# Output columns turned to rows by 32-partition block transposes on the vector engine, residual added by GpSimd

### Which function is being tuned?

```python
def agg(f):                                   # src, dst: 12500 edges, sorted by dst
    return f + jax.ops.segment_sum(f[src], dst, num_segments=N)

h   = jnp.maximum(_layernorm(x, axis=-1), 0.0)          # 50000 x 128
h   = agg(h)
h   = jnp.maximum(h @ w1 + b1, 0.0) @ w2 + b2           # 128 -> 512 -> 512
h   = jax.nn.elu(h)
h2  = agg(h)
out = x + (jnp.maximum(h2 @ w3 + b3, 0.0) @ w4 + b4)    # 512 -> 512 -> 128
```

### What does the change do?

TensorE's four transposes per tile go (all but those of the last two tiles). The vector engine turns `oT` instead, in `turn_out`, by four groups g of four instructions. Each takes 32 partitions of `oT` with 128 of their columns and writes them, transposed in blocks of 32x32, to 32 partitions of a new buffer `o_row`. Group 0 stands in chunk 1 between the minimum and the ELU, group 1 in chunk 2 ahead of the minimum, group 2 in chunk 2 between minimum and ELU, and group 3 in chunk 3 between minimum and ELU, where the vector engine's addition of the residual stood. GpSimd adds `o_row` to `x_res`, ahead of its last low part of the step. `oT` is free again when the last group is done, and the edge sums no longer share `HB` with the output.

```diff
+            def out_add(n, q):                      # GpSimd
+                pool.wait_ge(o_turned, n + 1)
+                pool.wait_ge(res_loaded[q], filled(n, q))
+                pool.tensor_tensor(x_res[:, q, :], x_res[:, q, :], o_row[:, :], ALU.add).then_inc(out_ready, 1)
...
+                if exists(i - 2) and i < T:
+                    out_add(i - 2, q)
                 if exists(i):
                     low_h2(i, 3, q)
...
             def bias_4(n):                          # ScalarE
                 act.wait_ge(l4_ps, KC * (n + 1))
-                wait(act, o_ps, n)
+                if isinstance(n, int) and n == T - 1:
+                    act.wait_ge(o_ps, 1)
+                else:
+                    wait(act, o_turned, n)
...
+            def turn_out(n, g):                     # vector engine
+                if g == 0:
+                    dve.wait_ge(oT_ready, n + 1)
+                    wait(dve, out_ready, n)
+                for f in range(4):
+                    last = dve.transpose(o_row[g * Q:(g + 1) * Q, :].rearrange("a (j f c) -> a j f c", j=SUB, f=4)[:, :, f, :],
+                                         oT[f * Q:(f + 1) * Q, :].rearrange("c (j g a) -> c j g a", j=SUB, g=4)[:, :, g, :])
+                if g == 3:
+                    last.then_inc(o_turned, 1)
...
+                    if c == 2 and exists(i - 2):
+                        turn_out(i - 2, 1)
                     if exists(i):
                         min_2(i, c)
+                    if c in (1, 2) and exists(i - 2):
+                        turn_out(i - 2, 2 * c - 2)
                     if c == 3:
                         if exists(i - 2):
-                            add_res(i - 2, q)
+                            turn_out(i - 2, 3)
                         edge_part(dve, general_case, edge_index, o + 1, q)
                     if exists(i):
                         elu_2(i, c)
...
             def transpose_out(n):                   # TensorE
                 pe.wait_ge(oT_ready, n + 1)
-                pe.wait_ge(e_sum_ready, min(n + E0 + 5, TE2) if isinstance(n, int) else n + E0 + 5)
+                if n == T - 2:
+                    pe.wait_ge(e_sum_ready, TE2)
...
-                    if c == 2 and exists(i - 2):
-                        transpose_out(i - 2)
                     if c == 3:
-                        newest = min(i, T + 1) - 2 if isinstance(i, int) else i - 2
-                        edge_part(pe, general_case, edge_product(newest), i + E0 + 3, 1 - q)
+                        edge_part(pe, general_case, edge_step, i + E0 + 3, 1 - q)
```

More of the change, by code:

```diff
@@ L99, in gnn_kernel @@
         oT = sb("oT", [P, ROWS])
+        o_row = sb("o_row", [P, ROWS])
         x_res = sb("x_res", [P, 2, SUB * D])
@@ L177, in gnn_kernel @@
         setup = sem("setup")
-        edge_tr, rows_stored, shifted = sem("edge_tr"), sem("rows_stored"), sem("shifted")
+        edge_tr, rows_stored = sem("edge_tr"), sem("rows_stored")
         rep_nat_ready, rep_tr, rep_ready = sem("rep_nat_ready"), sem("rep_tr"), sem("rep_ready")
@@ L210, in gnn_kernel @@
         l4_ps, oT_ready, o_ps, out_ready = sem("l4_ps"), sem("oT_ready"), sem("o_ps"), sem("out_ready")
+        o_turned = sem("o_turned")
         waited = sem("waited")
@@ L1299, in low_3 @@
                    .then_inc(a3_lo_ready, 1)
+            def turn_out(n, g):
[7 more added lines that the diff above has]
+                    last.then_inc(o_turned, 1)
             def add_res(n, q):
-                dve.wait_ge(o_ps, n + 1)
+                dve.wait_ge(o_ps, n - T + 3)
+                dve.wait_ge(out_ready, n)
                 dve.wait_ge(res_loaded[q], filled(n, q))
@@ L1449, in transpose_out @@
                 last.then_inc(o_ps, 1)
[L1451 to L1455, removed]
             def step(i, q):
```

### What does the profiler show before the change?

One profiled execution on the slowest core, in us unless ns is written; L12 is line 12 of the kernel. 1 busy time (PEld: TensorE's weight loads), 2 busy tenths in 40 slices (PEclk: granted clock), 3 DMA queues, 4 the chain that ended last, 5 costly groups with the idle time before them and its releaser, 6 DMA issues.

```text
span 3145.1 us, 54368 instructions
## 1 busy us (share of the span) xinstructions
PE 3043.8 (97%) x14319; PEld 2522.7 (80%) x14319; DVE 2150.3 (68%) x4558; ACT 2142.8 (68%) x3830; POOL 1471.0 (47%) x1294
## 2 busy tenths in 40 slices
PE   1899999999999999999999999999999999998998
PEld 1788888888888888888888888888888888886997
DVE  4566666766666666666666666667666666656887
ACT  2677777777777777777777777777777777763433
POOL 3334444444444444444444444444444444325776
PEclk9999999999999999999999999999999999998999
DMA  4245444544455444554445544455444554438886
GB/s 146 70 119 135 127 127 130 143 137 126 126 134 143 134 126 125 138 143 131 127 126 138 143 128 128 127 140 142 126 129 127 133 131 117 109 86 270 261 259 192
DMA packets 460329, 440.20 MB, mean 140 GB/s; under 512 B 39274, under 2 KB 341376, under 8 KB 460250
## 3 DMA queue, kind: packets, MB, share of 16 engines
q1 hardware_dynamic: 416580, 356.84, 40.7%
q0 software_dynamic: 39200, 76.39, 9.8%
q10 hardware_dynamic: 4470, 6.10, 0.6%
HBM read 215.00 MB, written 224.89 MB: 140 GB/s over the span
## 4 chain that ended last, share of the span: by engine, by line
PE 90%; POOL 3%; issue 3%; DMA 2%; DVE 1%; ACTq 0%; ACT 0%; SPq 0%; DVEq 0%; POOLq 0%
PE bank L1431 34%; PE bank L1419 34%; PE bank L1370 10%; PE bank L1440 8%; PE bank L1448 1%; POOL out L461 1%; DMA out<-x_res,out_all 1%; PE bank L607 1%; POOL z_out L446 1%; PE bank L597 1%; PE bank L1398 0%; DMA agg_table<-e_sum,rep_all 0%; DMA z_table<-z_out 0%; DMA z_out<-z_table,from_all 0%; DMA nat_i<-in_src 0%
## 5 line engine op out<-in xcount | busy, mean ns | idle before, releaser
L878 POOL TENSOR_TENSOR h_lo<-h,h_hi 128x512 fp32r<-128x512 f32 x392 | 507.8, 1295 | 1442.1 <-ACT h_hi L1025 1442.1
L1419 PE MATMUL bank<-a_hi,w_lo 128*128 128x512 f32 x1568 | 617.4, 394 | 0.0
L1431 PE MATMUL bank<-h_hi,w_lo 128*128 128x512 f32 x1568 | 616.8, 393 | 0.0
L1419 PE MATMUL bank<-a_hi,w_hi 128*128 128x512 f32 x1568 | 613.1, 391 | 0.9 <-DVE h L1287 0.9
L1419 PE MATMUL bank<-a_lo,w_hi 128*128 128x512 f32 x1568 | 613.6, 391 | 0.0
L1431 PE MATMUL bank<-h_lo,w_hi 128*128 128x512 f32 x1568 | 612.8, 391 | 0.0
L1431 PE MATMUL bank<-h_hi,w_hi 128*128 128x512 f32 x1568 | 611.2, 390 | 0.0
L1020 ACT ACTIVATE ex<-ex 128x512 f32<-128x512 f32 x392 | 247.8, 632 | 323.7 <-DVE ex L1280 323.7
L1025 ACT ACTIVATE h_hi<-h 128x512 fp32r<-128x512 f32 x392 | 248.1, 633 | 299.2 <-DVE h L1287 299.2
L1287 DVE SCALAR_TENSOR_TENSOR h<-ex,bank 128x512 f32<-128x512 f32 x392 | 269.3, 687 | 207.1 <-ACT ex L1020 206.2
L1280 DVE TENSOR_SCALAR ex<-bank 128x512 f32<-128x512 f32 x392 | 270.6, 690 | 180.1 <-ACT bank L1015 180.1
(11 more groups left out here) (167 smaller groups left out, 5666.0 us busy)
## 6 DMA issues: line engine op xcount, KB each, us to landing
z_table<-z_out SPq DMA_DIRECT2D x390, 256.0 KB, 4.2
own_table<-own SPq DMA_DIRECT2D x96, 320.0 KB, 2.2
x_in<-in_x SPq DMA_DIRECT2D x98, 256.0 KB, 4.5
agg_in<-agg_table SPq DMA_DIRECT2D x98, 256.0 KB, 3.7
hT_table<-h SPq DMA_DIRECT2D x392, 64.0 KB, 2.3
hT<-hT_table SPq DMA_DIRECT2D x98, 256.0 KB, 2.6
x_res<-in_x SPq DMA_DIRECT2D x98, 256.0 KB, 4.0
out<-x_res SPq DMA_DIRECT2D x98, 256.0 KB, 2.1
```

Source lines behind the costliest of these rows:

```text
L878: pool.tensor_tensor(h2_lo[:, q, c, :], h2[:, c % 2, :], h2_hi[:, q, c, :].bitcast(F32), ALU.subtract)\
L1419: last = pe.matmul(Y[c % 2][:, :], W[2][a][:, k * H + c * P:k * H + (c + 1) * P], A1[b][:, q, k, :], start=(k == 0 and m == 0), stop=(k == ...
L1431: last = pe.matmul(ZB(n, c)[:, :], W[3][a][:, k * H + c * P:k * H + (c + 1) * P], H2[b][:, q, k, :], start=(k == 0 and m == 0), stop=(k == ...
```

### How long did it take before?

| | |
|---|---|
| time, median of 3 runs | 3148.04 us (3147.49 to 3148.80) |
| the profiled execution, its own time | 3146.8 us |
| its span | 3145.1 us, granted TensorE clock 0.994 |
| TensorE (PE) busy | 3043.8 us, 97% |
| vector engine (DVE) busy | 2150.3 us, 68% |
| ScalarE (ACT) busy | 2142.8 us, 68% |
| GpSimd (POOL) busy | 1471.0 us, 47% |
| chain of waits that ended last | PE 90%, POOL 3%, issue 3%, DMA 2%, DVE 1% |

### What did the forecast say?

The loop of vector engine and ScalarE, about 27.7 us, would grow by 0.70 to 28.4 us a step, overtaking TensorE as the bound: 25 us more in all, 3173 us, lowered to 3168 us; range 3103 to 3205 us.

### Did it help?

New time over old: 1.0592, so slower.

The changed kernel took 3334.61 us (median of 4 runs, 3332.24 to 3336.62) against 3148.21 us for the kernel before on the same chip: the ratio is 1.0592, 95% interval 1.0574 to 1.0610. It is 186 us slower, about 1.9 us for each of the 98 tiles.

A forecast was written before the change was run, and what follows sets the result against it.

The forecast's parts named there:

- slower: Whole kernel: the loop of vector engine and ScalarE grows past TensorE's present pace; likeliest time 3168 us, chance 0.55.
- TensorE gains 42 us when its transposes go: TensorE in the loop: four output transposes cost 0.44 us a step; without them 42 us gained over 96 steps.
- The vector engine and ScalarE have a loop of their own that needs about 27.7 us: Minimum, exponential, ELU and ScalarE's chain to the next minimum: waits for TensorE only 0.47 us a step.
- A 128-column turn takes about 0.22 us, a group 0.88 us: Vector engine: estimated from a 512-column transpose of 0.62 us, 0.53 us of columns and 0.09 us fixed.
- the forecast's own sum: Groups add 0.12 us in chunk 1, 0.14 and 0.16 in chunk 2, 0.28 in chunk 3: 0.70 us a step.
- The free places and the sum: Groups set into vector engine waits of 0.74 and 0.70 us; loop 28.4 us, 0.26 us a step over the old pace.
- GpSimd's addition costs nothing: GpSimd's new addition of some 1.3 us falls into its idle time and should cost nothing.
- The way in which it could end faster: Groups take 0.75 us or less, or waits give way; TensorE sets the pace, 3106 us; chance of faster 0.36.

### Why was the prediction wrong: right mechanism, mis-sized transposes?

**The main cause.** Set between minimum, exponential and ELU, each group of four transposes took 1.24 to 1.42 us in places where 0.6 to 0.8 us were free, and made the loop of vector engine and ScalarE 30.2 us long, longer than the 28.1 us that TensorE had set before and the 27.7 us that it needs now. With the same sixteen instructions moved into other waits of the vector engine, the kernel took 3107 us instead of 3335 us. The groups were so long because each transpose works on other partitions than the one before it: with all sixteen reading and writing partitions 0 to 31, a group took 0.81 us and the kernel 3120 us.

The forecast was 3168 us, in a range up to 3205 us, with "slower" as the likeliest way. The direction came, and by the mechanism that it named, but the loss was 186 us instead of 20 us.

- **TensorE gains 42 us when its transposes go: right.** The forecast read 0.44 us a step from start to start. With the vector engine's transposes out and GpSimd's addition cut to one column the kernel took 3106 us, 40 us less than the kernel before; with the work whole but better placed it took 3107 us, also 40 us less. The step went from 28.14 to 27.71 us.
- **The vector engine and ScalarE have a loop of their own that needs about 27.7 us, with little to spare: right.** The forecast took 28.1 us less the 0.47 us a step that ScalarE was found to wait for TensorE. In the changed kernel ScalarE waits for TensorE no more, and TensorE waits 57 us in 1000 for the vector engine (33.0 us in layer 4 and 23.9 us in layer 1). Where TensorE sets a step of 27.71 us, with the transposes better placed, ScalarE's wait for it is down to 3.1 us in 1000, under 0.1 us a step.
- **A 128-column turn takes about 0.22 us, a group 0.88 us: this step failed.** It was scaled from a 512-column transpose followed by another kind of instruction, 0.62 us from start to start. For turns that stay in one set of partitions the scaling was good (0.20 us measured), but it left out that these turns change partitions. Then they take 0.31 us each, and three of the four groups have 0.11 to 0.12 us ahead of them: 1.24, 1.37, 1.39 and 1.42 us. In the forecast's own sum these sizes add 0.48, 0.63, 0.67 and 0.82 us where it had 0.12, 0.14, 0.16 and 0.28 us. That is 2.60 us, a step of 30.27 us (measured 30.24 us), and 3148 + 96 x 2.13 = 3352 us. The measured 3335 us is 17 us below; where these 17 us went was not looked into. This one term, short by 0.36 to 0.54 us in each group, accounts for the miss.
- **The free places and the sum: two small slips.** Group 0 (in chunk 1) and group 2 (in chunk 2) both stand in the wait between minimum and ELU, read as 0.70 us, yet the forecast has them add 0.12 and 0.16 us; 0.88 less 0.70 is 0.18 us for each. From start to start, as the groups are measured here, that place is 0.79 us wide (1.39 us from minimum to ELU, less 0.60 us), so the two readings lie on either side of what was used. And 0.70 us of growth less 0.47 us of reserve is 0.23 us a step, not 0.26 us. Each is worth less than 10 us.
- **The Trainium skill has the rule behind this,** in VectorE: DVE Perf Modes, section "Two Vector instructions with no wait between them": an instruction whose input starts in another group of 32 partitions than the input of the last one that read the same memory, or whose output starts in another group than the last output into that memory, starts only when all earlier ones have finished. The trace agrees. Within a group of the changed kernel the input moves on each time, and no overlap is left (0.31 us apart, 0.30 us long). The first group reads and writes from partition 0 on, like the 128-partition instructions ahead of it, and starts without a gap (0.60 us after the minimum); the three others write from partition 32, 64 and 96 on, and a gap of 0.11 to 0.12 us stands ahead of them. With all turns on partitions 0 to 31 both the spacing of 0.31 us and the gap are gone.
- **GpSimd's addition costs nothing: right here, but luck of the order.** With the addition cut to one column the changed kernel still took 3334 us. The reason given, idle time, was too simple: without the transposes ahead of it the addition ran beside a comparison on the vector engine, the comparison took 1.54 us instead of 0.29 us, and the kernel took 3152 us; with the addition cut to one column as well it took 3106 us.
- **The way in which it could end faster, a group of 0.75 us or less, TensorE setting the pace: not met.** The nearest run, with all turns on partitions 0 to 31 and 0.81 us a group, took 3120 us. There the forecast's sum gives 0.42 us of growth and a step of about 28.1 us, and 27.90 us were measured, so near the crossing the waits gave way by about 0.2 us. A group of 0.88 us would add four times 0.07 us a step to that, some 27 us in all: by this estimate about 3147 us, as fast as the kernel before. This was not tried.

### What carries over to other kernels?

Price a short instruction by start to start beside neighbours of its own kind and partitions, and ask for each whether it goes to other partitions than the one before; a long instruction divided by four says nothing of that. An engine that is 68% busy, as the vector engine was before the change, may have nothing to give at a chosen place: list its waits, ask which stay when it falls behind (here those of 2.1 us for GpSimd and of 1.2 us for ScalarE), and put new work into those, cut to their lengths. When a part is taken out to see its cost, look whether something behind it moved and now collides.

### What did the runs show of the hardware?

- Vector engine transposes of 32x128 fp32: 0.31 us apart when the input moves to another 32 partitions each time, 0.20 us apart when all read and write partitions 0 to 31. Four of them: 1.24 us against 0.81 us. A first one whose output goes to another 32 partitions than the instruction ahead wrote starts another 0.11 to 0.12 us late.
- A GpSimd addition of 128x512 fp32 (1.31 us) can hold up a vector comparison of 128x128 fp32: with the addition starting 0.14 us after it by the record, the comparison took 1.54 us instead of 0.29 us and ended with the addition; with the addition cut to one column it took 0.28 us. The Trainium skill, SBUF — State Buffer, section "SBUF: two separate sides", tells of a pair of ports that these two engines share under an exclusive lock: for certain instructions of the vector engine, whichever of the two engines starts first has the ports for its whole instruction, and the other waits. The trace agrees with a lock for a whole instruction; that the comparison takes part in it is read from its length alone. It does not agree with the order, if the recorded starts are taken as they are: the comparison had the earlier start and was the one that waited. In the changed kernel its start is 0.05 us ahead of the addition's, and there it took its usual 0.29 us. So a recorded start does not tell who has the ports.
